# The x1 residual of the first down pass: transposing DMAs and VectorE in place of identity matmuls, later tokens first

## What was changed

The first down pass no longer has the identity matmuls. The sync engine's DMAs transpose `x1T` into `x1tok`, a view of the memory of `z`, one DMA of 256 KB for each token tile (both halves): tiles 8 to 15 after the loads of MLP tiles 4 to 7, tiles 0 to 7 after the codes of MLP tile 8 are used up, since `codesZ` lies there. The pass takes token tiles 8 to 15 first, then 0 to 7. VectorE adds the two fp16 halves into a float32 row and evicts each bank with that row added; ScalarE evicts nothing there.

```diff
+        x1tok = view(Z, 0, f16, TT * 2 * H).rearrange("p (t a k n) -> p t a k n", t=TT, a=2, k=KT)
...
@@ sync engine
+            def turn_x1(tt):
+                sp.dma_start(x1tok[:, tt].rearrange("p a k n -> p (a k) n"),
+                             x1T[:, tt].rearrange("p a k n -> p (a k n)"), transpose=True)\
+                    .then_inc(x1_turned[int(tt < TT // 2)], 16)
+
+            sp.wait_ge(x1_lo, TT)
+            sp.wait_ge(ln_T, NB)
             for m in range(4, MT):
                 load_scales(m)
                 load_codes(m)
+                if m < 8:
+                    turn_x1(2 * m)
+                    turn_x1(2 * m + 1)
+                if m == 8:
+                    sp.wait_ge(lin_done, 4 + 9)
+                    sp.wait_ge(sq_ready, NS * 13)
+                    for tt in range(TT // 2):
+                        turn_x1(tt)
...
@@ ScalarE
-            act.wait_ge(lin_done, 4 + 9)
-            act.wait_ge(sq_ready, NS * 13)
-            act.wait_ge(gates_out, 32)
-            with act.Fori(0, NB) as b:
-                for j in range(2):
-                    act.wait_ge(d_done, 2 * b + j + 1)
-                    act.activation(z[:, 2 * b + j], d_bank[j], ACT.Copy, scale=1.0 / (WS * HS))\
-                        .then_inc(z_evac, 1)
+            act.wait_ge(z_evac, TT)
             mlp_tile(7, 1, 0, True, True, codesW, rest=False)
...
@@ VectorE
             mlp_tile(6, 0, True, True, codesZ)
+
+            def add_x1(first, b, j):
+                i, tt = 2 * b + j - first, 2 * b + j
+                if j == 0:
+                    dve.wait_ge(x1_turned[int(first == 0)], 16 * TT // 2)
+                dve.tensor_tensor(hidden_row[:, j], x1tok[:, tt, 0].rearrange("p k n -> p (k n)"),
+                                  x1tok[:, tt, 1].rearrange("p k n -> p (k n)"), ALU.add).then_inc(x1_sum, 1)
+                place = i if first else TT // 2 + i
+                dve.wait_ge(x1_sum, place + 1)
+                dve.wait_ge(d_done, place + 1)
+                dve.scalar_tensor_tensor(z[:, tt], d_bank[j], 1.0 / (WS * HS), hidden_row[:, j],
+                                         ALU.mult, ALU.add).then_inc(z_evac, 1)
+
+            dve.wait_ge(gates_out, 32)
+            dve.wait_ge(hid_lo, 4 * HALF)
+            with dve.Fori(NB // 2, NB) as b:
+                add_x1(TT // 2, b, 0)
+                add_x1(TT // 2, b, 1)
+            with dve.Fori(0, NB // 2) as b:
+                add_x1(0, b, 0)
+                add_x1(0, b, 1)
             mlp_tile(7, 1, True, True, codesW)
...
@@ TensorE
-            def down(b, j, half):
-
-                tt = 2 * b + j
-                wait(pe, z_evac, half * TT + tt - 1)
+            def down(b, j, half, first=0):
+
+                wait(pe, z_evac, half * TT + 2 * b + j - 1 + (first if half == 0 else 0))
...
-                    if half == 0 and s == 0:
-                        for k in range(KT):
-                            for a in range(2):
-                                pe.matmul(d_bank[j][:, k * P:(k + 1) * P], x1T[:, tt, a, k], identS,
-                                          start=False, stop=False)
...
-            down(0, 0, 0)
+
+            down(NB // 2, 0, 0, -TT // 2)
             pe.wait_ge(hid_mul, 4 * HALF)
-            down(0, 1, 0)
-            with pe.Fori(1, NB) as b:
-                down(b, 0, 0)
-                down(b, 1, 0)
+            down(NB // 2, 1, 0, -TT // 2)
+            with pe.Fori(NB // 2 + 1, NB) as b:
+                down(b, 0, 0, -TT // 2)
+                down(b, 1, 0, -TT // 2)
+            with pe.Fori(0, NB // 2) as b:
+                down(b, 0, 0, TT // 2)
+                down(b, 1, 0, TT // 2)
             mlp_tile(7, 1, True, z_evac, TT - 1)
```

More of the change, by code:

```diff
@@ L187, in adaln_kernel @@
             sem, ["d_done", "z_evac", "y_step", "x2_done", "xg_in"])
+        x1_turned, x1_sum = [sem("x1_turned_late"), sem("x1_turned_early")], sem("x1_sum")
         fgu_in, fd_in, gateb_in, o_done, o_mul, out_ready = map(
```

## The computation

```python
def _L0_attn_ref(x, codes_attn, ...):      # x: 8 x 256 tokens of 512
    ...
    attn = (q + k + v) / 3.0
    o = _lin_lora(attn, _dequant(codes_attn[3], scales_attn[3]), lora_A_h[3], lora_B_attn[3])
    x1 = x + o
    g = _lin_lora(x1, _dequant(codes_gu[0], scales_gu[0]), lora_A_h[4], lora_B_gu[0])
    u = _lin_lora(x1, _dequant(codes_gu[1], scales_gu[1]), lora_A_h[5], lora_B_gu[1])
    h = jax.nn.silu(g) * u                 # 1792 wide
    d = _lin_lora(h, _dequant(codes_down, scales_down), lora_A_down, lora_B_down)
    return x1 + d

h = _layernorm(x, axis=-1) * (1 + ca) + sa
x = x + ga * _L0_attn_ref(h, ...)
h = _layernorm(x, axis=-1) * (1 + cb) + sb
x = x + gb * _L0_ffn_ref(h, L0_ffn_W_gate, L0_ffn_W_up, L0_ffn_W_down)
```

## Baseline

| what | before |
|---|---|
| median of 3 runs | 912.5 us (912.28 to 912.9) |
| profiled execution, its own time | 912.49 us |
| its span | 910.7 us |
| TensorE matmul busy | 866.1 us (95%) |
| VectorE busy | 486.5 us (53%) |
| ScalarE busy | 465.5 us (51%) |
| GpSimd busy | 216.8 us (24%) |
| DMA, mean over the span | 65 GB/s |
| first down pass, about 306 to 387 us: TensorE busy | 80.46 of 81.00 us |

### Its profile

How to read it: one execution, slowest core, us unless ns; L and a number is a source line. 1 busy time by engine, 2 the same in 40 slices (tenths; PEclk the granted TensorE clock), 3 DMA queues, 4 the chain that set the end, 5 groups by cost and what they waited for, 6 DMA issues and landing times.

```text
span 910.7 us, 12782 instructions
## 1 busy us (share of the span) xinstructions
PE 866.1 (95%) x4178; PEld 415.6 (46%) x4178; DVE 486.5 (53%) x503; ACT 465.5 (51%) x544; POOL 216.8 (24%) x166
## 2 busy tenths in 40 slices
PE   2958799999999999999999999999999999999998
PEld 2833354444444445444444444454444444444443
DVE  4878755899988600068889627884112222212112
ACT  8869877887888711148888412224322311320320
POOL 2322631222222100022222211323311321320330
PEclk9979899999999999999999999999999999999999
DMA  8942402204222100023320402222001001001001
GB/s 297 345 95 56 152 1 70 70 1 141 69 69 70 36 0 0 0 65 80 97 73 0 162 36 85 88 70 104 0 24 46 0 12 58 0 12 58 0 0 46
DMA packets 19612, 58.83 MB, mean 65 GB/s; under 512 B 3824, under 2 KB 5744, under 8 KB 17920
## 3 DMA queue, kind: packets, MB, share of 16 engines
q1 hardware_dynamic: 19584, 58.46, 20.2%
HBM read 53.52 MB, written 4.93 MB: 64 GB/s over the span
## 4 chain that ended last, share of the span: by engine, by line
PE 55%; issue 9%; POOL 0%; DVE 0%; ACT 0%; POOLq 0%; DVEq 0%; ACTq 0%
PE bank L1121 20%; PE lora_bank L1138 11%; PE bank L933 8%; PE bank L935 8%; PE bank L934 8%; PE bank L1068 1%; POOL constants_region L363 0%; PE lora_bank L980 0%; DVE scratch_region L823 0%; PE lora_bank L982 0%; DVE weights_region L891 0%; POOL x_region L376 0%; DVE weights_region L894 0%; ACT hidden_region L483 0%; ACT z_region L592 0%
## 5 line engine op out<-in xcount | busy, mean ns | idle before, releaser
L381 POOL TENSOR_TENSOR hidden_region<-scratch_region,hidden_region 128x512 f32 x112 | 142.0, 1268 | 513.5 <-ACT hidden_region L483 513.5
L823 DVE SCALAR_TENSOR_TENSOR scratch_region<-bank,scratch_region 128x512 f32<-128x512 f32 x112 | 77.4, 691 | 269.5 <-PE bank L1121 146.1
L1121 PE MATMUL bank<-x_region,dequant_region 128*128 (+1 forms) x896 | 194.2, 379 | 0.6 <-DVE scratch_region L823 0.6
L933 PE MATMUL bank<-x_region,weights_region 128*128 128x512 f16 x448 | 169.8, 379 | 1.6 <-DVE weights_region L674 1.6
L934 PE MATMUL bank<-x_region,weights_region 128*128 128x512 f16 x448 | 169.8, 379 | 0.0
L935 PE MATMUL bank<-x_region,weights_region 128*128 128x512 f16 x448 | 169.8, 379 | 0.0
L628 DVE SCALAR_TENSOR_TENSOR dequant_region<-dequant_region 128x1536 f32<-128x1536 f32 x70 | 154.4, 2206 | 3.1 <-ACT dequant_region L437 0.7
L483 ACT ACTIVATE hidden_region<-scratch_region 128x512 f32 (+1 forms) x112 | 70.4, 629 | 165.6 <-DVE scratch_region L823 165.5
L1121 PEld LDWEIGHTS bank<-x_region,dequant_region 128*128 x896 | 87.6, 98 | 106.3 <-issue 1.0
L437 ACT ACTIVATE dequant_region<-dequant_region 128x1536 f32<-128x1536 f32 (+1 forms) x68 | 105.5, 1555 | 0.0
L437 ACT ACTIVATE dequant_region<-z_region 128x1536 f32<-128x1536 int32 (+1 forms) x61 | 96.4, 1589 | 6.6 <-DMA z_region<-in_codes_m 4.2
(11 more groups left out here) (114 smaller groups left out, 851.9 us busy)
## 6 DMA issues: line engine op xcount, KB each, us to landing
dequant_region<-in_scales_m SPq DMA_DIRECT2D x28, 384.0 KB, 5.2
z_region<-in_codes_m SPq DMA_DIRECT2D x9, 768.0 KB, 6.6
z_region<-in_codes_a SPq DMA_DIRECT2D x4, 1024.0 KB, 6.8
z_region<-in_x SPq DMA_DIRECT2D x8, 512.0 KB, 5.8
weights_region<-in_x SPq DMA_DIRECT2D x8, 512.0 KB, 3.5
weights_region<-gates SPq DMA_DIRECT2D x16, 256.0 KB, 3.6
out<-weights_region SPq DMA_DIRECT2D x16, 256.0 KB, 2.0
down_weights_region<-in_codes_m SPq DMA_DIRECT2D x5, 768.0 KB, 6.6
```

The source lines that it names most:

```text
L381: pool.tensor_tensor(dst[:, 1], hidden_row[:, s], dst[:, 0], ALU.subtract).then_inc(hid_lo, 1)
L823: dve.scalar_tensor_tensor(hidden_row[:, s], up_bank[s], scale, hidden_row[:, s], ALU.mult, ALU.mult)\
L933: pe.matmul(dst, lhs[0], rhs[0], start=first, stop=False)
L1121: last = pe.matmul(bk.rearrange("p (t n) -> p t n", t=4), F_gu[:, 2 * i + s, g, k * P:(k + 1) * P], h2T[:, bass.ds(4 * tg, 4), a, k], star ...
```

## Forecast, written ahead of the run

TensorE was taken to bound the kernel in the first down pass: 912.5 us less 7.2 for the identity matmuls and 0.3 for the moved eviction gives 905.0 us, between 903.5 and 911.

## Timing with the edit

Change in run time: -0.86%.

| | before | after |
|---|---|---|
| median | 912.7 us (912.28 to 913.84, 4 runs) | 905.43 us (903.93 to 906.55, 4 runs) |
| ratio after / before | | 0.9914, 95% interval 0.9898 to 0.9929 |
| profiled execution, its own time | 912.49 us | 906.55 us |
| its span | 910.7 us | 904.7 us |
| first down pass, first matmul to the first of the next MLP tile | 80.69 us | 72.52 us |

The kernel is 7.3 us faster by the medians.

The account below looks back on a forecast made before the run.

Parts of the forecast that it names:

- sixteen groups of eight identity matmuls: First down pass, TensorE: removing sixteen groups at 0.45 us each saves 7.2 us; a token tile falls from 4.98 to 4.53.
- the eviction moves from ScalarE: First eviction of the down pass: VectorE is free at 311.8 us, ScalarE's squares run until 316.06; may give 0.4 us more.
- VectorE's addition and eviction fit into a token tile: First down pass, VectorE: an addition and an eviction of about 0.69 us each fit three times into 4.53 us.
- the transposes would be ready: Late eight tiles: start about 316 us, needed near 352, leaving some 34 us, 4.3 us per 256 KB piece.
- The feared way to a slower kernel: Late transposes holding the queue 6.6 us each need 53 us; TensorE idles 19 us, time 924 us; chance of slower 0.18.

## Review

### Why the prediction was right

The cause of the gain is TensorE's own time for the identity matmuls. With only these put back into the changed kernel, the first down pass grew from 72.52 to 79.66 us and the kernel took 911.03 us, against 905.43 with the whole change and some 913 before. With only these taken out of the kernel before, the pass fell from 80.69 to 74.13 us and the kernel took 907.57 us.

- That sixteen groups of eight identity matmuls at 0.45 us lie on the path that sets the end, and give 7.2 us, was right: they measured 79.66 - 72.52 = 7.14 us. After the change no wait of TensorE is listed in the pass, and from its end to the end of the span it is 523.5 to 523.6 us in the kernel before, the kernel after and the four kernels of the experiments, so the gain lasted.
- That the eviction moves from ScalarE, still at work on its early squares, to VectorE, which is free, was the right mechanism, and its term was mis-sized: the forecast spoke of 0.4 us and put 0.3 into its sum. The transfer, with the new order of the tokens, is worth 1.03 us with the identity matmuls present (80.69 - 79.66) and 1.61 us without them (74.13 - 72.52). With the identity matmuls gone TensorE comes sooner to the third token tile, and with ScalarE still evicting it waited 1.60 us there instead of 0.70. The term was below even the wait of the kernel before, and left out that the change itself would have made it longer. The pass therefore gained 80.69 - 72.52 = 8.17 us and not 7.5.
- That VectorE's addition and eviction fit into a token tile was right: 0.68 and 0.69 us in 4.53 us, and VectorE then waited 3.24 us for TensorE on nearly every tile.
- That the transposes would be ready was right, with much room. The eight late-starting ones could take some 34 us by the forecast. Three rounds of them, one after another, took 39.3 us, so one takes about 13 us, 1.6 us for a piece of 256 KB; in the changed kernel the DMA engines were quiet from 335 us on, and the first addition that needed the tiles ran at 350.46. With the transposes left out, the pass was just as long, 72.52 us, and so was the time from ScalarE's first step on the codes of MLP tile 4, near 216 us, to the pass: 91.8 us in all six kernels.
- The feared way to a slower kernel, late transposes that leave TensorE idle, can be forced but was far off: each late piece held the queue a median of 1.34 us, not 6.6. With the late transposes done three times over, TensorE stood idle 5.3 us, lost another 1.7 us to a lower clock, and the one run took 912.04 us, all but the old time. The forecast had counted only the idle time.
- The forecast was 905.0 us and the measured median 905.43; that they lie so close is in part luck. The pass alone would have made it about 904.5 (912.7 - 8.2). What made up the rest stood ahead of the pass: it began at 306.45 us before and at 308.67 after. Of these 2.2 us, 1.8 had passed before any changed instruction ran. The granted clock from 50 to 100 us was 0.77 there and 0.84 before, and in all six profiled kernels the scales of MLP tile 3 were issued at 173.8 to 174.1 us where it was 0.84 and at 174.7 to 175.6 where it was 0.77; why it differs, no run shows. At an equal mean clock of the span, 0.987, the median before was 912.3 us and one run after took 903.93, 8.4 us less. The remaining 0.4 us lie in a wait that also varied without transposes (2.13 to 2.80 us), and whether the first two transposes cost any of it stays open.

The Trainium skill bears on the transposes in two places. Its page "DMA: Bandwidth & Descriptors", section "Latency and other measured facts", gives 261 GB/s for a transposing DMA with a non-contiguous middle dimension. Here 24 pieces of 256 KB in 39.3 us are 160 GB/s, waits between the rounds included, and 191 GB/s were moved while the DMA engines were fully busy. The measurement decides; whether that page's case is the one here, no run shows. The page "VectorE: DVE Perf Modes" of the Trainium skill, section "The three transpose paths", puts one 128x128 block of bf16 at 1309 ns by DMA. A piece here holds eight such blocks of 2-byte values and took 1.6 us in the run of pieces, so the blocks overlap, within a piece or between pieces.

### What to carry to other kernels

Work that TensorE does only to add a term costs its full time where TensorE bounds the stage, here 7.14 us. Adding the term in the eviction was free here: VectorE needed 1.37 us of the 4.53 us of a token tile, and the term was ready before the first bank needed it. When a stage gets shorter, work out anew where its first hand-over to another engine falls: a wait of 0.70 us grew to 1.60 here when ScalarE kept the eviction. For a transfer that takes a just-freed buffer, compare the time from the freeing to the first use with a whole round of the transfers; here 32 us against 13.

### What the hardware showed beyond that

- With the late transposes done three times over, TensorE was idle for 5.15 us in the middle of a dense pass (a start 5.3 us late). Its granted clock behind that was 0.50, the 1.2 GHz level, in the stretch from 359.5 to 361 us; nine matmuls took 3.64 us instead of 1.94, and from 364 us on the clock was 1.00 again. After the waits of 0.70 and 1.60 us at the third token tile it stayed 1.00 (317 to 318.6 us in the kernel before, 319 to 321 us without the identity matmuls). That stall was dearer than its length: 5.3 us of waiting cost 7.0 us.
- In the run of eight, a transposing DMA of 256 KB held the sync engine's queue 1.25 to 1.91 us, median 1.34. Of a pair issued right behind the load of a tile's codes, which together held it 6.1 to 6.2 us, one took up to 4.79 us.
- In the kernel after, the DMA engines were 94% busy at 170 GB/s from 318 to 335 us, with the transposes and the loads of two sets of scales; with three rounds of late transposes they were 100% busy at 191 GB/s with transposes alone from 345 to 352 us. In neither stretch did the matmuls slow (0.38 us each, 0.216 us apart), nor, in the first, VectorE's additions (0.68 us).
